# The scaled reflector row of a Householder step, written by GpSimd instead of VectorE

### What does this kernel compute?

```python
# layer 1 (the others: graph convolution with batch norm, edge attention, graph convolution + LSTM windows)
deg = jnp.sum(A, axis=0) + jnp.sum(A, axis=1) - jnp.diagonal(A)
L = jnp.diag(deg) - A
L_norm = d_inv_sqrt[:, None] * L * d_inv_sqrt[None, :]
_, U = jnp.linalg.eigh(L_norm)
agg = jnp.einsum('mn,bnd->bmd', U.T, features)
h = jax.nn.relu(agg @ W1 + b1)
out = h @ W2 + b2
return jnp.einsum('nm,bmd->bnd', U, out)
```

### Which lines change?

VectorE's scaling of raw into pv is gone, and with it its wait for the kept copy two steps back. GpSimd, after its wait for the reciprocals, multiplies the two into a new scalar BOTH, waits for itself, then (from the third step on) for w two steps back, and writes pv as raw times BOTH broadcast along the row. Only then does it make SIGMA and FACTOR. hv grows by one slot per buffer.

```diff
--- before.py
+++ after.py
@@ -272,7 +272,7 @@
         seg = sb("seg", [P, E + 1])
         pen_f, pen_b, con_f, con_b = [sb(n, [P, E]) for n in ("pen_f", "pen_b", "con_f", "con_b")]
         reflectors, h_rows_sb = sb("reflectors", [1, 4, 2, P]), sb("h_rows_sb", [1, 10, P])
-        hv = sb("hv", [1, 2, 18])
+        hv = sb("hv", [1, 2, 19])
 
         v_nat, v_t, jw_sb, jvw = av[:, 0, :], av[:, 1, :], wv[:, 0, :], wv[:, 1, :]
         jdif, jdsq, josq, jsign = w_sb[:, :], diag_mat[:, :], scaled[:, :], u_nat[:, :]
@@ -314,7 +314,7 @@
         solved, wy_t, wy_n = dst_1h[0:HALF, 0, :], dst_1h[:, 1, :], rot[0:HALF, :]
         iso, iso_shift = sc[:, 22:23], sc[:, 23:24]
 
-        SUM, LEAD2, NORM2, LENGTH, PER_LENGTH, SIGN, PY, MIXED, LIVE, SQUARED, FACTOR, SIGMA, NOTHING, LEAD, ROUGH, _, INVERSES = range(17)
+        SUM, LEAD2, NORM2, LENGTH, PER_LENGTH, SIGN, PY, MIXED, LIVE, SQUARED, FACTOR, SIGMA, NOTHING, LEAD, ROUGH, _, INVERSES, _, BOTH = range(19)
 
         def scalar(h, k, n=1):
             return hv[:, h % 2, k:k + n]
@@ -1656,6 +1656,11 @@
                     return
                 k = h + 1
                 pool.wait_ge(s["h_rv"], h + 1)
+                link(pool.tensor_tensor(scalar(h, BOTH), scalar(h, INVERSES), scalar(h, INVERSES + 1), ALU.mult))
+                if h > 1:
+                    pool.wait_ge(s["h_w"], h - 1)
+                pool.tensor_tensor(pv(h)[:, k:P], raw(h)[:, k:P], scalar(h, BOTH).broadcast_to([1, P - k]), ALU.mult)\
+                    .then_inc(s["h_pv"], 1)
                 pool.tensor_tensor(scalar(h, SIGMA), sizes(h)[:, 0:1], before(h, FACTOR), ALU.mult).then_inc(s["h_scale"], 1)
                 pool.tensor_tensor(scalar(h, FACTOR), scalar(h, INVERSES), before(h, SIGMA), ALU.mult).then_inc(s["h_scale"], 1)
                 pool.wait_ge(s["h_pv"], h + 1)
@@ -2057,9 +2062,6 @@
                 link(stt(sizes(h), scalar(h, NORM2).broadcast_to([1, 2]), scalar(h, PER_LENGTH), scalar(h, ROUGH, 2), ALU.mult, ALU.add))
                 dve.reciprocal(scalar(h, INVERSES, 2), sizes(h)).then_inc(s["h_rv"], 1)
                 dve.wait_ge(s["h_rv"], h + 1)
-                if h > 1:
-                    dve.wait_ge(s["h_pv_kept"], h - 1)
-                ts(pv(h)[:, k:P], raw(h)[:, k:P], scalar(h, INVERSES), scalar(h, INVERSES + 1), ALU.mult, ALU.mult).then_inc(s["h_pv"], 1)
 
             def dve_kept_products():
```

### Where does the old version spend its time?

One profiled execution on the slowest core, in us unless ns is written; L12 is line 12 of the kernel. 1 busy time (PEld: TensorE's weight loads), 2 busy tenths in 40 slices (PEclk: granted clock), 3 DMA queues, 4 the chain that ended last, 5 costly groups with the idle time before them and its releaser, 6 DMA issues.

```text
span 450.8 us, 8856 instructions; the slowest of 8 cores (437.3 to 450.8 us)
## 1 busy us (share of the span) xinstructions
PE 395.8 (88%) x2274; PEld 307.9 (68%) x2274; DVE 323.9 (72%) x1411; ACT 282.5 (63%) x980; POOL 173.7 (39%) x634
## 2 busy tenths in 40 slices
PE   1799999999999998879889899898799989989994
PEld 1597867767777776657655666665577867857993
DVE  4756649899889887897478688878845755634555
ACT  1744547777777785763677777776534552466674
POOL 0235536667666665553255455545410000001110
PEclk9998569999999999985699999999969999999998
DMA  6990000000000000000000000000000000000001
GB/s 181 281 243 2 1 2 0 3 1 2 2 2 2 1 3 1 2 2 2 1 1 2 2 2 1 2 2 2 2 2 0 2 1 1 1 0 0 1 2 47
DMA packets 6915, 9.07 MB, mean 20 GB/s; under 512 B 672, under 2 KB 3664, under 8 KB 6864
## 3 DMA queue, kind: packets, MB, share of 16 engines
q1 hardware_dynamic: 6626, 8.35, 6.6%
q10 hardware_dynamic: 238, 0.16, 0.3%
HBM read 7.93 MB, written 0.52 MB: 19 GB/s over the span
## 4 chain that ended last, share of the span: by engine, by line
PE 54%; ACT 15%; DVE 11%; POOL 9%; issue 8%; DMA 1%; POOLq 0%; ACTq 0%; DVEq 0%
PE bank L1106 5%; PE bank L543 3%; PE bank L670 3%; PE bank L1114 2%; PE bank L701 2%; PE bank L660 2%; PE bank L899 2%; PE bank L702 2%; ACT ht L1263 2%; PE bank L553 2%; PE bank L677 2%; PE bank L588 2%; ACT ms L1263 2%; PE bank L599 2%; PE bank L626 2%
## 5 line engine op out<-in xcount | busy, mean ns | idle before, releaser
L660 PEld LDWEIGHTS bank<-hv,reflectors 1*128 1x128 f32 x124 | 19.2, 193 | 34.6 <-issue 18.8
L1754 POOL COPY hid_t<-feat_t 128x128 f32<-128x128 f32 (+1 forms) x10 | 4.3, 464 | 94.3 <-DVE feat_t L2344 94.3
L670 PE MATMUL bank<-a_sb,pair 128*128 128x161 f32 (+62 forms) x126 | 30.6, 327 | 7.2 <-ACT a_sb L1395 7.0
L543 PE MATMUL bank<-at,w_t 128*128 128x512 f32 x64 | 33.7, 609 | 0.0
L701 PE MATMUL bank<-h_rows_sb 1*128 1x127 f32 (+62 forms) x126 | 28.8, 310 | 3.3 <-DVE h_rows_sb L2035 2.7
L1659 POOL TENSOR_TENSOR hv<-reflectors,hv 1x1 f32<-1x1 f32 x63 | 11.3, 180 | 52.8 <-DVE hv L2058 51.0
L670 PEld LDWEIGHTS bank<-a_sb,pair 128*128 128x128 f32 x126 | 21.9, 213 | 13.0 <-ACT pair L1382 7.2
L1593 ACT ACTIVATE hid_t<-bank,gate_b 128x128 f32<-128x128 f32 (+3 forms) x72 | 26.2, 424 | 6.9 <-PE bank L1114 4.0
L677 PE MATMUL bank<-a_sb,con 128*128 128x161 f32 (+62 forms) x126 | 27.2, 300 | 0.8 <-ACT xs L1392 0.8
L1648 POOL TENSOR_SCALAR hv<-hv,reflectors 1x1 f32<-1x1 f32 x63 | 16.6, 264 | 27.4 <-DVE reflectors L2028 23.3
L660 PE MATMUL bank<-hv,reflectors 1*128 1x1 f32 x124 | 24.4, 264 | 3.0 <-DVE reflectors L2028 3.0
(11 more groups left out here) (413 smaller groups left out, 1252.6 us busy)
## 6 DMA issues: line engine op xcount, KB each, us to landing
out<-x SPq DMA_DIRECT2D x2, 256.0 KB, 2.3
con<-in_constants SPq DMA_DIRECT2D x1, 483.5 KB, 4.0
w_nat<-in_L_gnn_W SPq DMA_DIRECT2D x2, 128.0 KB, 6.8
e_int<-in_L_gnn_src ACTq DMA_DIRECT2D x1, 128.0 KB
l_w<-in_L_gnn_W SPq DMA_DIRECT2D x2, 64.0 KB
wg<-in_L_gnn_Wg SPq DMA_DIRECT2D x2, 64.0 KB
adj_n<-in_adj SPq DMA_DIRECT2D x1, 64.0 KB, 4.1
x<-in_x SPq DMA_DIRECT2D x4, 0.5 KB, 11.0
```

Of the source, the lines that this page charges most:

```text
L543: mm(l0_mid[k][:, :], w_t[:, WB_W1 + k, :], at[n % 2][:, :, :], start=True, stop=True).then_inc(s["l0_hid"], 1)
L660: mm(h_ct, raw(h), before(h, FACTOR), start=True, stop=True).then_inc(s["h_ct"], 1)
L670: mm(bank[5][:, k:n], pair[:, h:h + 2 * P - 1:2], a_sb[:, k:n], start=True, stop=True).then_inc(s["h_rows"], 1)
```

### How long did it take before?

| | |
|---|---|
| measured, median of 3 | 452.7 us (448.96 to 453.0) |
| the profiled execution, its own time | 452.58 us |
| its span, slowest core (core 3) | 450.8 us (437.3 to 450.8 over the cores) |
| TensorE busy | 395.8 us, 88% |
| VectorE busy | 323.9 us, 72% |
| ScalarE busy | 282.5 us, 63% |
| GpSimd busy | 173.7 us, 39% |

### Faster or slower?

The kernel now needs 2.9% more time.

The changed kernel takes 461.69 us (median, 459.89 to 463.83) against 450.83 us for the kernel before in the same set of runs. The ratio is 1.0291, 95% interval 1.0237 to 1.0346: slower, by about 13 us, and outside the predicted range.

What follows compares the result with a forecast made beforehand. TensorE was taken as nearest limit (busy 37.05 of 40 us), VectorE close behind. Per turn, minus 0.25 us plus some 0.2 us gave minus 4 to plus 3 us over 16 turns, mostly absorbed: 452.0 us, range 447.5 to 457.5.

Steps and rivals of the forecast that it cites:

- GpSimd has room, 0.8 us a step: GpSimd, each Householder step: it waits 51.0 us for the reciprocals before this block, leaving room for the two added operations.
- the 0.52 us ahead of the tangent product: GpSimd's tail grows 0.5 us, about its wait before the tangent product, which therefore stays or moves 0.1 us.
- 0.2 us a turn for later scalars, z rows and leads: GpSimd, each Jacobi turn: estimated cost of some 0.2 us from later scale factors, z rows and leads.
- 0.25 us after the fourth step's reciprocals: VectorE gains about 0.25 us because a matrix operation lies between the reciprocals and its first reader of pv.
- 0.25 us after the second's: VectorE gains about 0.25 us because the 128x128 reciprocal of the tangents comes before its reader of pv.
- The price of the operations: On GpSimd, the product of two scalars takes 0.18 us and the row 0.34 to 0.35 us.
- the draw after the first step's reciprocals: On VectorE, a matrix operation covers pv's delay after the first step, so nothing is gained or lost.
- the loss after the third's: On VectorE, the reader of pv comes at once after the third step, so 0.25 us is lost.
- The rival told beside the forecast: Reflector recurrence is the path: each of 63 steps pays 0.25 us, 16 us, for 468 us; slower by over 1%: 0.23.
- Most of it absorbed since TensorE's order is fixed.: Jacobi turns: most of the net minus 4 to plus 3 us over 16 turns disappears, as TensorE's order is fixed.

### Why was the prediction wrong?

The kernel became slower by 2.9% (1.0237 to 1.0346), 461.69 against 450.83 us, where no change beyond 1% was forecast as likeliest, at 452.0 us with a range to 457.5.

**Main cause.** GpSimd's queue at the head of each Jacobi turn. There it runs, without a wait for another engine, the scalars, the p row, the kept copy of pv (three operations), the z row and the lead of the next step, and VectorE's norm of the next row (L2043, L2048 after) waits for the lead. Before the change that row of work ended 0.18 us before VectorE was ready for it (158.15 against 158.33 in turn 7). The change made it 0.5 us longer, and VectorE stood idle for 0.54 us. With only the two new operations added as spare work and pv left on VectorE, the kernel was 1.9% slower (1.0112 to 1.0269). With the kept copy moved behind the lead, the changed kernel was back at 1.0094 of the kernel before (1.0010 to 1.0178), and the time from the reciprocals that head a turn to the next step's at 4.32 us instead of 4.81 (before the change: 4.34).

**The step that failed: "GpSimd has room, 0.8 us a step".** The prediction took the 51.0 us that GpSimd waits for the reciprocals, in front of its block of work, as room for two more operations inside the block. But work that can start only when the reciprocals are there cannot use a wait that lies ahead of them. It needs a wait behind them, before the lead, and in turns 2 to 7 that was 0.52, 0.51 and 0.28 us at three steps of a turn and nothing at the head, although GpSimd waited 0.70 us there ahead of the block. The prediction looked behind the reciprocals only once, at the 0.52 us ahead of the tangent product, where it was right. So its estimate of 0.2 us a turn for later scalars, z rows and leads was too small: from the head of the turn to the next step 0.47 us were lost.

**Gains that did not come.** The forecast gave VectorE 0.25 us after the fourth step's reciprocals, which head the next turn, and 0.25 us after the second's. The first of these was used up by pv itself. In turns 5 and 6 the matrix operation behind the reciprocals began 0.19 us after they did instead of 0.44, but GpSimd's pv was done at 0.84 us instead of 0.51, and VectorE's reader of pv began at 0.98 instead of 0.97. (In turn 7 even that operation came no earlier, 0.50 us instead of 0.44 on the slowest core; why is open.) After the second step's reciprocals VectorE's reader of pv did begin 0.24 us earlier (1.06 us after them instead of 1.30), but the stretch shrank only by 0.04 us; what ended it instead was not tried. VectorE's busy time fell by 18.7 us, and its waits for TensorE ahead of one matrix operation (dif, L1966) grew from 7.6 to 16.2 us. Work taken from an engine that then waits was no gain here.

**What was right.** The price of the operations (335 and 181 ns), the draw after the first step's reciprocals (4.41 us to the next step's before, 4.40 after), and the loss after the third's, where VectorE reads pv at once: 0.25 us forecast, 0.29 measured. The size is near by some luck: the reader of pv moved by 0.36 us (1.01 us after the reciprocals began instead of 0.65), as GpSimd's row began 0.25 us after the product where 0.20 was reckoned, and the reader 0.18 us after the row's end where it had been 0.14, and 0.07 us of the whole was absorbed. This loss is what stays when the queue is relieved; that kernel was 0.9% (0.1 to 1.8%) above the kernel before. The rival told beside the forecast, 0.25 us in each of 63 steps for 468 us, had the sign but not the mechanism: only two of four steps paid, 0.47 and 0.29 us.

**"Most of it absorbed since TensorE's order is fixed."** The prediction let most of a delay vanish in TensorE's waits, and gave no row for it. It was not absorbed: in turns 2 to 7 without a fall of the clock the loss is 0.72 us a turn.

**A term that was missing: TensorE's clock.** In turns 3 to 6 the kernel before never left the upper level; the changed kernel fell to the lower one for 3.4 us in 11 of 32 turns (eight cores, four turns). Ahead of such a fall on core 0 TensorE was busy for 18.89 of 20.4 us, with no wait over 0.5 us; in the matching 20.4 us before the change it was busy for 19.43. Over the 16 turns the time at the lower level grew by 16.2 us, averaged over the cores, from 31.1 to 47.3 us. Turns with such a fall took 0.37 to 0.44 us longer for each us of it than the same turn without (19.72 against 18.22 us in turn 3), so that is an estimated 6 to 7 us of the 13.2 us by which the turns grew. The Trainium skill, "TensorE: Matmul & The Clock Gate", section "Terms", puts the penalty of time at a throttled clock at that time times the share of pulses withheld, here a half; these turns lie below it, with 0.37 to 0.44. The falls went with the queue at the head of the turn rather than with the length of the turns, as far as these few executions can show it; why is open. With the kept copy moved behind the lead the time at the lower level was back at 31.2 us, and with the two operations as spare work it was 40.7 us. With pv written by one GpSimd operation instead of two, turns 2 to 7 were as short as with the kept copy moved (106.50 and 106.73 us), but the step at the head of the turn took 4.67 us instead of 4.32, and the mean granted clock of its executions was 0.951 instead of 0.959 (0.944 in the changed kernel). A trial with extra matmuls in TensorE's waits cut this time from 47.3 to 31.3 us, but the kernel with them took 457.59 us against 447.36 for the kernel before with the same matmuls, 10.2 us apart, and the extra matmuls cost about 2 us themselves. So the size of the clock's share is argued from equal turns, and that trial does not settle it.

The sum, then, is an estimated 6 to 7 us from the clock and, by difference, 6 to 7 us direct. Of the direct part 4.3 us were measured in turns 2 to 7 and minus 0.6 in turns 11 to 14; the rest falls in turns where the two cannot be told apart.

### What carries over to other kernels?

Before moving work to an engine that looks idle, look for its waits behind the point where the new work can start, and ask who waits for what stands last in its queue: waits ahead of that point, here 0.8 us a step, give no room. Put what nobody waits for behind what somebody waits for: moving one block of three operations took away two thirds of this loss. Compare the granted clock turn by turn as well: here a delay of 0.7 us a turn came with 16 us more at the lower clock.

### What did the runs show of the hardware?

- On one partition the row operation costs nearly the same on both engines for rows of up to 127 elements: 327 ns on VectorE (a TENSOR_SCALAR with two scalars) and 335 ns on GpSimd (a TENSOR_TENSOR with a broadcast scalar). The Trainium skill, "GPSIMD Engine Reference", section "4.1 Engine selection", counts GpSimd about twice as slow for elementwise operations with two inputs; these rows do not show that, though the two are not the same operation; the measurement decides for this size.
- On GpSimd a row scaled by two scalars in one TENSOR_SCALAR takes 417 ns (median), a TENSOR_TENSOR with one broadcast scalar 334 ns; the same TENSOR_SCALAR takes 327 ns (mean) on VectorE.
- TensorE's granted clock fell from 2.4 to 1.2 GHz although TensorE had been busy for 18.89 of the 20.4 us ahead, with no wait over 0.5 us among them.
